# Last attention's output product placed behind two score blocks of the first attention in TensorE's order

### Which function is being tuned?

```python
# 1: 16 heads of 16, causal window of 128 keys plus the first 16 keys
qkv = x @ w_qkv.T
x = _layernorm(x + windowed_attention(heads(q), heads(k), heads(v)) @ w_out.T)
# 2: one head of 256, causal, keys and values from ctx
q, k, v = x @ wq.T + bq, ctx @ wk.T + bk, ctx @ wv.T + bv
x = _layernorm(x + softmax(causal(q @ k.T / 16)) @ v)
# 3: 8 heads of 32; token group e (64 tokens) uses only the first 256 / 2**e features
xn = _layernorm(x) * norm_w + norm_b
for e in range(4):                       # m = 256, 128, 64, 32
    q_e, k_e, v_e = (xn_e[..., :m] @ w[:, :m].T + b for w, b in ((q_w, q_b), (k_w, k_b), (v_w, v_b)))
att = softmax(q @ k.T / 16) @ v
for e in range(4):
    out_e = pad(att_e[..., :m] @ o_w[:m, :m].T + o_b[:m]) + x_e
x = _layernorm(out)
```

### What was edited?

In TensorE's order the output product of the third attention, `C4`, comes behind the score blocks (3, 0) and (3, 1) of the first attention and directly ahead of `products(1)`. In the last two steps nothing stands between, so their order is as before. No other engine's order, no wait and no bank is touched.

```diff
                 products(0)
                 scores(2, 2)
+                scores(3, 0)
+                scores(3, 1)
                 if last_one or second_last:
                     keep_busy(10, "m1")
                 if on("C", t):
                     C4(t)
-                scores(3, 0)
-                scores(3, 1)
                 products(1)
                 scores(3, 2)
                 products(2)
```

### What does the profiler show before the change?

The page is one execution under the profiler, slowest core; times in us unless marked ns, Lnnn a source line. Parts: engine busy times, 40 slices in busy tenths (PEclk is TensorE's granted clock), DMA queues, the critical chain, the costliest instruction groups (busy, mean ns, idle before and its releaser), DMA issues.

```text
span 719.7 us, 18113 instructions
## 1 busy us (share of the span) xinstructions
PE 672.6 (93%) x6265; PEld 488.7 (68%) x6265; DVE 487.0 (68%) x1803; ACT 349.5 (49%) x753; POOL 252.9 (35%) x444
## 2 busy tenths in 40 slices
PE   8798899999999999999999999999999999979885
PEld 5356577777767777777767677677777677757553
DVE  3657386767768686677758676767868677776452
ACT  2134546473644646364453646445463736435331
POOL 3132425343333425234242534324343433314220
PEclk9799999999999999999999999999999999999998
DMA  8934233251604224160613415061432516000000
GB/s 266 251 106 134 87 110 112 81 156 43 184 25 148 71 92 142 45 189 15 179 55 88 131 66 168 16 188 46 125 94 89 148 45 177 17 30 3 15 16 15
DMA packets 46895, 71.40 MB, mean 99 GB/s; under 512 B 3761, under 2 KB 39281, under 8 KB 43761
## 3 DMA queue, kind: packets, MB, share of 16 engines
q1 hardware_dynamic: 46832, 70.67, 32.9%
HBM read 41.30 MB, written 29.36 MB: 98 GB/s over the span
## 4 chain that ended last, share of the span: by engine, by line
PE 77%; DVE 12%; issue 6%; ACT 2%; DMA 1%; POOL 1%; SPq 0%; DVEq 0%; ACTq 0%; POOLq 0%
PE misc L814 10%; PE misc L820 7%; PE acc L814 7%; PE acc L1020 6%; DVE rsum L709 4%; PE misc L1096 4%; PE acc L1073 4%; PE row_ps L881 4%; PE row_ps L814 3%; PE col_ps L993 2%; PE row_ps L903 2%; PE col_ps L1045 2%; DVE XN L782 2%; PE misc L952 2%; PE row_ps L873 2%
## 5 line engine op out<-in xcount | busy, mean ns | idle before, releaser
L676 DVE CUSTOM_DVE_ANT_0 unused<-row_ps,CST 128x256 f32<-128x256 f32 x256 | 92.5, 420 | 7.1 <-issue 6.7
L409 POOL TENSOR_TENSOR parts<-rest,parts 128x512 bf16<-128x512 f32 x32 | 42.3, 1322 | 154.2 <-ACT parts L463 154.2
L416 POOL TENSOR_TENSOR rstd<-vare,minus_half 128x2 f32<-128x2 f32 (+1 forms) x48 | 38.9, 810 | 139.4 <-DVE nmean L603 89.7
L548 ACT ACTIVATE PT<-col_ps 128x512 f32<-128x512 f32 x128 | 69.4, 596 | 32.1 <-PE col_ps L1047 31.4
L401 POOL TENSOR_SCALAR_AFFINE_SELECT PT<-PT 128x512 f32<-128x512 f32 x128 | 82.1, 641 | 0.0
L709 DVE RECIPROCAL rsum<-acc 128x128 f32<-128x128 f32 (+1 forms) x64 | 36.9, 615 | 56.5 <-PE acc L1020 56.5
L814 PE MATMUL acc<-XT,W 128*128 128x256 f32 x256 | 69.6, 390 | 1.6 <-DMA XT<-in_xT 1.5
L666 DVE TENSOR_REDUCE nmax<-row_ps 128x4 f32<-128x512 f32 x64 | 43.4, 678 | 24.7 <-PE row_ps L876 14.1
L396 POOL TENSOR_TENSOR pool_fence<-minus_half 128x1 f32<-128x1 f32 x128 | 25.0, 195 | 86.2 <-ACT PT L548 86.1
L814 PEld LDWEIGHTS acc<-XT,W 128*128 128x128 f32 x256 | 46.0, 193 | 12.3 <-issue 4.3
L881 PE MATMUL row_ps<-K,Q 96*128 96x256 bf16 x256 | 49.7, 276 | 1.9 <-DVE nmax L676 1.4
(11 more groups left out here) (152 smaller groups left out, 1727.9 us busy)
## 6 DMA issues: line engine op xcount, KB each, us to landing
stacks_dram<-parts SPq DMA_DIRECT2D x32, 384.0 KB, 4.2
Q<-stacks_dram SPq DMA_DIRECT2D x16, 768.0 KB, 5.4
K<-stacks_dram SPq DMA_DIRECT2D x16, 768.0 KB, 5.5
stacks_dram<-parts SPq DMA_DIRECT2D x32, 256.0 KB, 3.5
XT<-in_xT SPq DMA_DIRECT2D x16, 256.0 KB, 3.2
stacks_dram<-parts SPq DMA_DIRECT2D x32, 128.0 KB, 2.5
XR<-in_x SPq DMA_DIRECT2D x16, 256.0 KB, 2.8
CT<-in_ctxT SPq DMA_DIRECT2D x16, 256.0 KB, 3.2
```

What stands on the lines that cost most here:

```text
L409: nc.gpsimd.tensor_tensor(parts[:, i, 2, :, :].rearrange("p m t -> p (m t)"), rest[:, i, :], parts[:, i, 1, :, :].rearrange("p m t -> p (m ...
L548: nc.scalar.activation(PT1[:, j // 3, j % 3, :], BANKS[COL_BANKS1[j % 3]], ACT.Exp, scale=0.25).then_inc(exp1, 1)
L676: last = nc.vector.tensor_tensor_reduce(unused[:, h, :], row_ps[:, j % 2, u * S:u * S + S], mask_last[:], -1.0, 3.0e38, ALU.add, ALU.min, ...
```

### How fast was the old version?

| | before |
|---|---|
| time, median of 3 | 720.13 us (719.5 to 720.64) |
| profiled execution: its time, its span | 721.47 us, 719.7 us |
| granted TensorE clock, mean | 0.987 |
| TensorE matmul busy | 672.6 us, 93% |
| VectorE busy | 487.0 us, 68% |
| ScalarE busy | 349.5 us, 49% |
| GpSimd busy | 252.9 us, 35% |
| chain that ended last, by engine | PE 77%, DVE 12%, issue 6%, ACT 2% |

### What was expected?

The prediction took TensorE, 93% busy, to bound the kernel. A loss of 0.05 to 0.25 us a step, likeliest 0.14, times 14 steps made 2.0 us and 722.1 us, with a range from 719.4 to 724.2 us.

### Faster or slower?

Run time went up by 0.68%.

| | before | after |
|---|---|---|
| time, median of 6 runs each | 720.11 us (718.16 to 720.76) | 725.99 us (725.61 to 728.76) |
| ratio after / before, 95% interval | | 1.0068 (1.0041 to 1.0095) |
| profiled execution: its time, its span | 721.47 us, 719.7 us | 725.61 us, 723.8 us |
| TensorE matmul busy | 672.6 us | 677.3 us |

The kernel became slower by 0.7%, between 0.4 and 0.95%. The medians are 5.9 us apart; the ratio stands for 4.9 us.

What follows compares the result with a forecast made beforehand.

Steps and rivals of the forecast that it cites:

- What bounds the kernel there: In the changed steps TensorE bounds; its 0.38 us wait is traded for two of about 0.5 us together.
- TensorE's own delay: At the products behind the moved score blocks and output product: they come 0.1 to 0.25 us later.
- VectorE's slack: VectorE's sum starts 0.75 us later; 0.55 us idle ahead of the division's second half; some 0.2 us reach last transpose.
- The likeliest case: Per step where the change acts: a loss of 0.14 us, within 0.05 to 0.25 us, over 14 steps.
- The sum: Whole kernel: 0.14 us a step times 14 steps is 2.0 us, giving 722.1 us, a little slower.
- The other side: Ahead of output product: score blocks fill gap, saving 0.38 us in 14 steps, 714.8 us; chance of over 0.2% faster 0.10.

### Why was the prediction wrong?

**What bounds the kernel there.** The forecast was that TensorE bounds these steps, and that its short wait ahead of the third attention's output product, for VectorE's reads of the PSUM bank, cannot be won, since the two score blocks must themselves wait for ScalarE's exponentials. It held. The wait of 0.38 us in a step went, and 0.33 us of waiting came ahead of the first block and 0.15 us ahead of the second (it starts 0.48 us behind the first, where the two stood 0.33 us apart before). The blocks start 0.66 and 1.14 us behind the start of the exponentials, where 0.61 and 1.16 us were forecast.

**TensorE's own delay, forecast at 0.1 to 0.25 us a step.** It was 0.02 us: the products behind the moved blocks start, against the exponentials ahead of them, 0.02 us later than before. The longer waits cost 0.10 us, and the output product behind them took 0.09 us less.

**VectorE's slack, the step that failed.** Between the third attention's output product and the first attention's, VectorE adds the first into `Y3`, takes the statistics of a norm and divides the first attention's result. The forecast had this work start 0.75 us late, 0.2 us of it reach the last transpose, and TensorE's own delay mostly cover that. The sum came 0.68 us late, close to it. But VectorE's instructions were taken at their old lengths, with nothing in the sum for a longer one: a small `tensor_scalar` of 128x2 in the norm's statistics fell under one of GpSimd's selects and took 0.65 us instead of 0.35. So VectorE was 0.98 us late at the division. The rest of its stretch took up 0.66 us, the last transpose starts 0.32 us late, 0.06 us of that were slack, and TensorE, not late itself, waits 0.26 us for it in each of the 14 steps. The likeliest case had 0.14 us a step for everything.

What the runs say of it: with VectorE's statistics behind both halves of the division, the changed order and the old one take 493.62 and 493.61 us for the same 12 steps, so TensorE's own order costs 0.01 us in 12 steps. With TensorE's order as before and one VectorE instruction of 0.69 us added ahead of the sum, the kernel took 726.35 us, as slow as the changed one; there the sum was 0.60 us late, another small instruction was the longer one, and TensorE waited 0.18 us a step. With only the first of the two score blocks moved it took 719.74 us, and no instruction was longer. **The main cause is the late start of VectorE's work between the third attention's output product and the first attention's: moved by 0.68 us and lengthened by 0.30 us, against 0.72 us that this stretch could take up, it makes TensorE wait 0.26 us a step.** By these numbers the 0.68 us alone would have fitted, and the longer instruction tips it over; no run delayed VectorE in its old order without a longer instruction, so this share is worked out and not shown by itself.

**The sum.** Forecast were 2.0 us and 722.1 us, with 724.2 us as the upper end; the medians lie 5.9 us apart, at 725.99 us. 14 steps of 0.26 us make 3.6 us, which alone would be 723.8 us and still inside the range. Another 0.9 us stand in four waits of TensorE for row maxima from VectorE, each just behind the point where the engines' loop jumps back, 4.77 us together before and 5.67 us after, which the forecast did not have. The same waits come to 6.1 us with VectorE alone delayed and to 3.4 us with the statistics moved behind the division, so they go with VectorE's lateness; how is not shown. What is left of the 5.9 us, 1.3 us, is not assigned; it lies within the measurement's interval (3.0 to 6.8 us by the ratio). The profiled execution of the changed kernel lost 1.7 us to the clock in one of its last steps, told below; whether that belongs to the change is open.

**The other side.** The strongest way to a faster kernel was that the blocks fill the gap: 0.38 us in 14 steps, 714.8 us. They do not, as they start where the forecast put them. The gap itself was a little larger than the one step showed: 6.5 us in the 14 steps, as it was 0.58 us in the first of them and some 0.7 us in the last three. Moving the first block alone saved 0.15 us a step in the trace, and its time, 0.9985 of the kernel before, is not clear of the measurement.

### What carries over to other kernels?

When an operation moves on the bounding engine, look at the work that the other engine has between it and the next product that waits for that engine, and compare the move with what this stretch can take up: here 0.72 us, of which 0.55 us was idle, stood against a move of 0.68 us. It would have been just enough, but the durations themselves shifted by 0.30 us, so a margin that thin is none. When the idle is used up, permuting the work inside the stretch, here the statistics put between the two halves of the division, gives nothing clear of the measurement (725.64 us); taking 1.6 us of work out of it gives all of it back (721.24 us, against 721.76 us with the old order).

### What did the runs show of the hardware?

**Small VectorE instructions ended with GpSimd's select.** The same 128x2 `tensor_scalar` took 0.17 us with no select running, 0.35 us when one was under way for part of it, and 0.65 us when one started with it; each longer one ended within 0.02 us of the select. With VectorE delayed, the first `tensor_scalar` started 0.05 us ahead of the select and kept its 0.17 us, and the next one took 0.63 us instead of 0.15. The group over the whole kernel, before and after, as line, engine, operation, form, count, then busy us and mean ns:

```profile
L602 DVE TENSOR_SCALAR vare<-mv 128x2 f32<-128x2 f32 x32 | 7.8, 243 | 0.6
```

```profile
L602 DVE TENSOR_SCALAR vare<-mv 128x2 f32<-128x2 f32 x32 | 12.0, 374 | 0.6
```

The Trainium skill, SBUF — State Buffer, section "SBUF: two separate sides", says that VectorE in a two-port mode and GpSimd take a shared pair of ports in turn, that it is "an **exclusive lock**, not a bandwidth split", and that the loser is blocked for the whole of the other's instruction. The durations above agree with that: what was lost is the rest of the select, not a share. In which mode the `tensor_scalar` ran, no trace shows, and a hold the other way is not to be seen: the select that started 0.05 us behind a `tensor_scalar` kept its 0.64 us.

**VectorE's gap at a loop's back edge.** From its last instruction of a pass to the first of the next, with no semaphore to wait for in the profile, VectorE stood 2.54 to 2.89 us before, 2.86 to 2.89 us after, 2.95 to 3.00 us with VectorE alone delayed and down to 2.3 us with the statistics moved behind the division. What sets it is open. After the change:

```profile
291.08 0.76 DVE L799 TENSOR_TENSOR Y<-misc,XR 128x256 f32<-128x256 f32 x2 [1.32 <-PE misc L1096]
294.70 0.69 DVE L666 TENSOR_REDUCE nmax<-row_ps 128x4 f32<-128x512 f32 x1 [2.86 <-issue]
```

**The clock.** In the profiled execution of the changed kernel the granted clock fell to its lower level, 1.2 GHz, between 694 and 695 us, behind 1.92 us in which TensorE waited for `XN` in the step t = 17, and rose again before 699 us. The kernel before had waited 1.83 us there and stayed at 2.4 GHz. Stretches of the kernel after (us, busy time and instructions of PE, PEld, DVE, ACT, POOL, then the granted clock):

```profile
693.00:695.00 2.00, 1.12 (x4) 1.01 (x5) 0.43 (x2) 0.00 (x0) 0.00 (x0) 0.89 0.00 0
695.00:697.00 2.00, 2.00 (x8) 1.78 (x7) 1.22 (x6) 0.00 (x0) 0.00 (x0) 0.50 0.00 0
697.00:699.00 2.00, 2.00 (x10) 1.74 (x10) 0.82 (x7) 0.79 (x2) 0.89 (x2) 0.75 0.00 0
```

and of the kernel before, the same work:

```profile
690.00:692.00 2.00, 0.55 (x3) 0.53 (x4) 1.09 (x5) 0.00 (x0) 0.00 (x0) 1.00 0.00 0
692.00:694.00 2.00, 2.00 (x14) 1.85 (x13) 1.13 (x5) 0.00 (x0) 0.00 (x0) 1.00 0.00 0
```

From this output product to the last one it is 21.69 us after (715.57 - 693.88) and 19.98 us before (711.43 - 691.45), 1.7 us more with nothing changed there in the program. No other trace of this study shows the fall at this place, so it is not counted to the change.
